# Sorted mixture-of-experts: slots rounded to 64, two experts in the column halves of one tile

## The chip, the cores and the metric

The kernel runs on one core of a Trainium2 chip. The metric is the device time of one execution in microseconds (us). TensorE (PE in the profile) multiplies, VectorE (DVE) and ScalarE (ACT) work on its results, GpSimd (POOL) issues the indirect transfers, SyncE (SP) the plain ones.

## The reference

A chain of four layers on 1024 tokens of 192 channels: two convolution-like attention blocks, a causal attention with a 16-expert feed-forward layer (L2), and a causal attention with a dense feed-forward and an 8-expert layer with one shared expert (L3). The change concerns the two expert layers. All matrix products are in fp32.

```
# L2, 16 experts, top 2; L3 is the same with 8 experts and a shared one
probs = softmax(x @ w_router); vals, idx = top_k(probs, 2); vals /= vals.sum()
for e in range(E):
    gate, up = split(x @ w_gate_up[e], 2)      # 192 -> 2 x 384
    out += combine[:, e] * ((silu(gate) * up) @ w_down[e])   # 384 -> 192
```

## The kernel before

Each of the 1024 tokens has two picks, so 2048 rows go to experts. `route` (L1659) makes the router's logits, takes the top two and their weights, and copies the normed tokens into M. `sort_tokens` (L1765) counts the picks of each expert on TensorE, rounds each expert's count up to a multiple of 128, sums the counts, and gives each pick a slot. GpSimd then scatters the rows of M, one indirect transfer for 128 picks, into a slot table in DRAM that was filled with zeros early in the kernel. While it does so, TensorE runs the shared expert in the second layer and dummy products (`fill`, L198) in the first; the fillers stand in both layers. A slot tile of 128 rows belongs to one expert, so 2048 picks need up to 16 + E - 1 tiles: 31 for 16 experts, 23 for 8. The number is fixed at build; tiles that no expert needs are worked on as well.

`experts` (L1942) walks the slot tiles in a software pipeline. `pipeline` (L1918) unrolls the first and last steps and puts two steps in a loop of the engine's own sequencer; each engine has its own list of jobs with lags in steps, and semaphores tie them together:

- SyncE loads 128 rows (L1969).
- TensorE, in each step: turns the rows of tile s (two transposes, L1991), runs up of tile s-1 (four products of 96 channels by 128 rows against 384 columns, L2001), turns the hidden rows of tile s-2 (three transposes, L2010), and runs down of tile s-3 (three products, L2018). Before up and before down its sequencer reads the tile's expert number from SBUF into a register (`value_load`, L1985), and the weights are addressed by it where they lie.
- ScalarE brings the turned rows to SBUF (L2037), takes SiLU of the gate (L2045) and brings out y (L2051).
- VectorE multiplies SiLU's result with up (L2065) and brings out the turned hidden rows (L2071).
- GpSimd writes y to the picks' places in DRAM with an indirect transfer (L2089).

An fp32 product is two instructions in the trace. The weights of a layer stand in SBUF as `gu` (96 partitions, two channel halves) and `dn` (128 partitions). Part of that room serves the attention ahead as work space, so some experts' weights come late: `dn_loads` during `route` (first layer) or the dense feed-forward (second), `gu_loads` in `sort_tokens` (first) or `route` (second). TensorE waits for all of them once ahead of the pipeline (L2028).

Of the kernel before, what the change touches and what calls it, by code (L numbers as in the profile page):

```python
# [35 lines left out]
SORTED_TILES = {E: PICKS + E - 1 for E in (16, 8)}  # L36
SLOT_TILES = SORTED_TILES[16]

# [171 lines left out]

def dense(nc, out, lhs, rhs, n_rows=(CH, CH), pe=None, chunk_ready=None):
# [80 lines left out]
def empty_slots(nc, env, sp, piece):  # L292
# [3 lines left out]
    sp.dma_start(slots[:, :, 0:C], env.zeros[:, None, :].to_broadcast([P, hi - lo, C])).then_inc(env.slots_zeroed, 16)  # L296
    sp.dma_start(slots[:, :, C:C + 1], env.spare_ids[:, lo:hi, None].bitcast(F32),
# [1083 lines left out]
def causal_project(nc, env, w, rope, inner, late_from, loads, loads_done):  # L1381
# [13 lines left out]
    with stage(nc, env.names) as (block, sem):  # L1395
# [19 lines left out]
        def _(pool):  # L1415
# [5 lines left out]
            if w.pair_xT is not None:  # L1421
                for ip in range(PAIRS):
                    chain(nc.gpsimd.memset(w.pair_xT[CH:CH + 1, ip, 1, :], 1.0))
# [235 lines left out]
def route(nc, env, w, first, later_loads=()):  # L1659
# [5 lines left out]
    with stage(nc, env.names) as (block, sem):  # L1665
# [10 lines left out]
        def _(dve):  # L1676
# [10 lines left out]
            chain(nc.vector.tensor_copy(w.logits[:, :, :], banks[:, 2, 0:TILES * E].rearrange("p (t e) -> p t e", e=E)))  # L1687
# [17 lines left out]
        def _(pool):  # L1705
            pool.wait_ge(normed, 1 if first else 2)
            nc.gpsimd.tensor_copy(w.M[:, :, 0:C], xn[:, :, :]).then_inc(kept, 1)
            pool.wait_ge(kept, 1)
            own_ids(nc, env, w, kept, span(0, TILES), 0)
            pool.wait_ge(kept, 2)  # L1710

        @block.scalar
        def _(act):
            load_function(nc, env, ACT.Exp)
            for p in range(PAIRS):
                for c in range(2):
                    act.wait_ge(turned, 2 * p + c + 1)
                    nc.scalar.activation(xTs[p][0:CH, c, :], banks[0:CH, 3 * p + c, :],
                                         ACT.Identity if first else ACT.Copy,
                                         scale=w.nw2[:, c:c + 1] if first else 1.0).then_inc(xT_ready, 1)  # L1720
# [4 lines left out]
        def _(pe):  # L1725
# [15 lines left out]
            else:  # L1741
                fill(nc, env, 60, 7)
                pe.wait_ge(normed, 1)
                turn_pair(nc, banks, xn, ident, turned, 0, 0)
                pe.wait_ge(normed, 2)
                turn_pair(nc, banks, xn, ident, turned, 1, 3)
# [18 lines left out]
def sort_tokens(nc, env, w):  # L1765
# [3 lines left out]
    banks, E = env.banks, w.experts  # L1769
    with stage(nc, env.names) as (block, sem):  # L1770
# [8 lines left out]
        def _(dve):  # L1779
# [7 lines left out]
            chain(nc.vector.tensor_scalar(w.count[:, :], banks[:, 1, 0:E], float(P - 1), None, ALU.add))  # L1787
            chain(nc.vector.tensor_scalar(w.count[:, :], w.count[:, :], P.bit_length() - 1, None, ALU.logical_shift_right))
# [5 lines left out]
            chain(nc.vector.scalar_tensor_tensor(w.slots[:, :, :], w.first[:, None, :].to_broadcast([P, PICKS, E]), float(P),  # L1794
# [5 lines left out]

            chain(nc.vector.tensor_tensor(w.passed[:, :, :], env.iota[0:1, 0:SORTED_TILES[E], None].to_broadcast([1, SORTED_TILES[E], E]),
                                          end[0:1, None, :].to_broadcast([1, SORTED_TILES[E], E]), ALU.is_ge))
            chain(nc.vector.tensor_reduce(w.owner[:, :], w.passed[:, :, :], AX.X, ALU.add))
            chain(nc.vector.tensor_scalar(w.tile_expert[:, 0:SORTED_TILES[E]], w.owner[:, :], float(E - 1), None, ALU.min))
# [26 lines left out]
        def _(pe):  # L1831
# [10 lines left out]
            if w.shared:  # L1842
                pe.wait_ge(w.experts_loaded, 16 * (len(w.expert_loads) + len(w.last_loads)))
                for ip in range(IMAGES // PAIR):
                    for f in range(NF):
                        if ip > 0:
                            pe.wait_ge(shared_h, NF * (ip - 1) + f + 1)
                        for n in range(2):
                            at = n * EF + f * P
                            ins = dense(nc, banks[:, 2 + n * NF + f, :], lambda k, r: w.gu[0:r, one, k, at:at + P],  # L1850
                                        lambda k, r: w.pair_xT[0:r, ip, k, :])
                        ins.then_inc(shared_up, 1)
                for ip in range(IMAGES // PAIR):
                    pe.wait_ge(shared_h, NF * ip + NF)
                    for half in range(2):
                        if ip > 0:
                            pe.wait_ge(shared_added, 2 * (ip - 1) + half + 1)
                        for t in (2 * half, 2 * half + 1):
                            for f in range(NF):
                                ins = nc.tensor.matmul(banks[:, half, t % 2 * C:(t % 2 + 1) * C],  # L1860
                                                       w.shared_hT[:, ip, f, t * P:(t + 1) * P], w.dn[:, one, f, :],
# [26 lines left out]
def own_ids(nc, env, w, sem, tiles, k):  # L1888


    nc.gpsimd.tensor_copy(w.M[:, tiles, C:C + 1].bitcast(I32), env.pick_ids[:, tiles, k:k + 1]).then_inc(sem, 1)
# [50 lines left out]
def experts(nc, env, w):  # L1942
# [5 lines left out]
    with stage(nc, env.names) as (block, sem):  # L1948
# [8 lines left out]
        slots = w.slots_dram[:, 0:C]  # L1957
# [24 lines left out]
        def _(pe):  # L1982
            def expert_of(i):
                at = slice(i, i + 1) if isinstance(i, int) else bass.ds(i, 1)
                return pe.value_load(w.tile_expert[0:1, at], min_val=0, max_val=w.stored - 1)  # L1985

            def turn(i, par, half):
                pe.wait_ge(x_loaded[par], half * 16 + 16)
                pe.wait_ge(xT_out, i + 1)
                for c in range(2):  # L1990
                    ins = nc.tensor.transpose(banks[0:CH, par, c * P:(c + 1) * P], w.xin[:, par, c * CH:(c + 1) * CH],  # L1991
                                              ident[:, :])
# [35 lines left out]
            pe.wait_ge(w.experts_loaded, 16 * (len(w.expert_loads) + len(w.last_loads)))  # L2028
# [557 lines left out]
```

## Time and profile before

| | us |
|---|---|
| median of 3 runs | 1219.79 |
| lowest and highest run | 1218.36, 1225.13 |
| profiled execution | 1229.74 |
| its span | 1227.7 |

The span is from the first instruction to the last of the profiled execution. Busy time of an engine is the time in which at least one of its instructions is under way; register, branch and semaphore instructions of its sequencer are not in it, and the views name them PEq, PEldq, DVEq and so on.

### The profile page before, as it was taken

The numbers are of one execution on the slowest core, as the hardware profiler recorded it, in microseconds if no ns is written. First come the engines' busy times: TensorE is split into PE (matmuls) and PEld (weight loads), VectorE is DVE, ScalarE is ACT, GpSimd is POOL, SyncE is SP. The second block draws the span as 40 slices with busy tenths as digits, with TensorE's granted clock in tenths as the row PEclk, the third lists the DMA queues.
The fourth block names the chain that finished last, engine by engine and source line by source line (L and its number), as shares of the span: only waits on it lengthen the run. The fifth ranks groups of instructions, "written<-read, shape, count | busy, mean of one in ns | idle before, by whom it ended". The sixth has DMA issues, their size and how long they took to land. (4 is left out here: it accounts for less than half of the span.)

```text
span 1227.7 us, 25009 instructions
## 1 busy us (share of the span) xinstructions
PE 1105.1 (90%) x9522; PEld 772.2 (63%) x9523; DVE 537.1 (44%) x1523; ACT 361.5 (29%) x886; POOL 102.8 (8%) x143
## 2 busy tenths in 40 slices
PE   4999999998898799999998789997899999999994
PEld 2677577766566457655677557775556746756773
DVE  6361336324426227876785012222857832421223
ACT  3123312331422335523541033331135521112221
POOL 2000000000000000000002302221000000050221
PEclk9898989999999889999999799998999999899997
DMA  9010001000100000066007121112620010111113
GB/s 236 5 42 16 1 2 42 12 1 15 41 1 25 1 1 2 2 135 136 2 1 241 40 40 45 51 45 71 161 52 2 2 68 0 40 52 38 46 45 96
DMA packets 42780, 56.86 MB, mean 46 GB/s; under 512 B 17238, under 2 KB 38935, under 8 KB 41563
## 3 DMA queue, kind: packets, MB, share of 16 engines
q1 hardware_dynamic: 31610, 46.98, 14.7%
q0 software_dynamic: 4128, 8.48, 2.1%
q8 instruction: 71, 1.16, 0.4%
q10 hardware_dynamic: 6944, 0.03, 0.4%
q14 instruction: 27, 0.21, 0.1%
HBM read 40.78 MB, written 14.59 MB: 45 GB/s over the span
## 5 line engine op out<-in xcount | busy, mean ns | idle before, releaser
L2001 PE MATMUL banks<-gu,sxT 96*128 x432 | 150.0, 490 | 1.2 <-ACT sxT L2037 1.2
L198 PE MATMUL banks<-mask,ident 128*128 128x256 bf16 x948 | 122.6, 285 | 22.2 <-PEq L91 7.2
L2065 DVE TENSOR_TENSOR h<-sg,banks 128x384 f32<-128x384 f32 x54 | 29.9, 554 | 220.7 <-ACT sg L2045 220.7
L198 PEld LDWEIGHTS banks<-mask,ident 128*128 128x128 bf16 x948 | 94.5, 102 | 46.0 <-issue 30.1
L1309 ACT ACTIVATE work<-banks,nmax 128x128 f32<-128x128 f32 (+1 forms) x288 | 97.1, 422 | 81.7 <-DVE nmax L1340 81.7
L2001 PEld LDWEIGHTS banks<-gu,sxT 96*128 96x128 f32 x432 | 78.5, 192 | 45.2 <-issue 2.5
L1340 DVE TENSOR_REDUCE nmax<-banks 128x2 f32<-128x256 f32 (+1 forms) x144 | 73.7, 552 | 44.4 <-PE banks L1250 41.4
L217 PE MATMUL banks<-xT,weights 96*128 96x512 f32 (+3 forms) x160 | 81.3, 651 | 4.7 <-ACT xT L1479 2.4
L699 ACT ACTIVATE work<-banks 98x1024 f32<-98x1024 f32 (+1 forms) x48 | 49.1, 1023 | 117.1 <-PE banks L545 117.1
L545 PE MATMUL banks<-Q,K 64*98 64x196 f32 (+2 forms) x960 | 73.6, 292 | 9.6 <-ACT work L699 9.5
L545 PEld LDWEIGHTS banks<-Q,K 64*98 64x98 f32 (+1 forms) x960 | 62.3, 171 | 23.8 <-issue 22.6
L1349 DVE COPY work<-banks 128x256 f32<-128x256 f32 (+1 forms) x144 | 73.0, 547 | 2.0 <-PE banks L1261 1.8
L804 DVE TENSOR_REDUCE nmax<-banks 98x4 f32<-98x784 f32 (+1 forms) x48 | 52.6, 1099 | 46.6 <-PE banks L498 46.4
L2089 POOL DMA_INDIRECT picks_out<-y,ids x54 | 51.8, 959 | 222.7 <-ACT y L2051 222.7
L2018 PE MATMUL banks<-dn,ehT 128*128 x324 | 62.0, 327 | 2.0 <-ACT y L2051 1.3
L1261 PE MATMUL banks<-small,work 128*128 128x128 f32 x432 | 60.0, 274 | 0.5
L2045 ACT ACTIVATE sg<-banks 128x384 f32<-128x384 f32 x54 | 26.5, 490 | 109.9 <-PE banks L2001 109.9
L217 PE MATMUL banks<-gu,weights 96*128 96x512 f32 x128 | 56.5, 594 | 2.0 <-ACT gu L1479 2.0
L217 PEld LDWEIGHTS banks<-xT,weights 96*128 96x128 f32 (+3 forms) x160 | 30.6, 201 | 39.6 <-issue 33.8
L498 PE MATMUL banks<-K,Q 64*98 64x196 f32 (+1 forms) x384 | 47.9, 368 | 7.2 <-DVE nmax L804 7.0
L2018 PEld LDWEIGHTS banks<-dn,ehT 128*128 128x128 f32 x324 | 51.3, 190 | 3.1 <-issue 3.1
L1261 PEld LDWEIGHTS banks<-small,work 128*128 128x128 f32 x432 | 49.1, 141 | 3.5 <-ACT work L1309 2.1
(270 smaller groups left out, 1594.0 us busy)
## 6 DMA issues: line engine op xcount, KB each, us to landing
gu<-in_L2f_gu SPq DMA_DIRECT2D x1, 8064.0 KB
xin<-slots SPq DMA_DIRECT2D x54, 96.0 KB, 1.9
slots<-zeros SPq DMA_DIRECT2D x12, 384.0 KB, 3.2
dn<-in_L2f_dn SPq DMA_DIRECT2D x1, 4608.0 KB
gu<-in_L3f_gu SPq DMA_DIRECT2D x1, 4032.0 KB
weights<-in_L_weights SPq DMA_DIRECT2D x2, 1008.0 KB
dn<-in_L3f_dn SPq DMA_DIRECT2D x1, 2016.0 KB
w<-in_L3a_w SPq DMA_DIRECT2D x3, 576.0 KB, 6.8
```

Source lines behind the costliest of these rows:

```text
L198: nc.tensor.matmul(env.banks[:, bank, first:first + 2 * P], env.ident16[:, :], env.mask16[:, :, :], start=True, stop=True)
L217: ins = nc.tensor.matmul(out, lhs(k, rows), rhs(k, rows), start=(k == 0), stop=(k == 1))
L545: ins = nc.tensor.matmul(self.env.banks[0:ck, 4 + hh, at:at + nq], k[r, k0:k0 + ck], q[r, q0:q0 + nq], start=True, stop=True)
L699: nc.scalar.activation(w.PT[0:ck, u % 3, :, :], self.env.banks[0:ck, 4:6, :], ACT.Exp).then_inc(self.exp_ready, 1)
L804: nc.vector.tensor_reduce(w.nmax[0:ck, b % 2, 0:2, :, g].rearrange("p t s -> p s t"), banks[0:ck, near[0]:near[0] + 2, 0:2 * keys].rearran ...
L1261: ins = nc.tensor.transpose(PTb(u)[:, j * (t + 1) + c, :], w.Pr[:, u % 4, j, c * P:(c + 1) * P], ident[:, :])
L1309: ins = nc.scalar.activation(w.Pr[:, u % 4, j, 0:width(t)], S(u)[:, j, 0:width(t)], ACT.Exp, bias=w.nmax[:, u % 4, j:j + 1])
L1340: nc.vector.tensor_reduce(w.nmax[:, u % 4, :], S(u)[:, :, 0:width(t)], AX.X, ALU.max, negate=True).then_inc(max_ready, 1)
L1349: nc.vector.tensor_copy(w.PT[:, u % WEIGH_RING, 0:n, :], PTb(u)[:, 0:n, :]).then_inc(copied, 1)
L2001: ins = nc.tensor.matmul(banks[:, 2 + 2 * par + n, 0:EF], w.sxT[:, par, k, :], w.gu[:, bass.ds(e, 1), k, n * EF:(n + 1) * EF].rearrange("p ...
L2018: ins = nc.tensor.matmul(banks[:, 7, 0:C], w.ehT[:, par, f, :], w.dn[:, bass.ds(e, 1), f, :].rearrange("p o c -> p (o c)"), start=(f == 0) ...
L2089: nc.gpsimd.indirect_dma_start(env.picks_out[:, :], bass.IndirectOffsetOnAxis(ap=w.ids[:, i:i + 1].bitcast(U32), axis=0), w.y[:, i % 2, :] ...
```

## The change

Each expert's count is rounded up to 64 instead of 128. A slot tile of 128 rows holds two groups of 64, each with its own expert: 47 groups in 24 tiles for 16 experts, 39 groups in 20 tiles for 8. Channels are split 128 + 64 instead of 96 + 96, and the last 64 stand twice in a slot row, so that they lie on both partition halves after the transposes. Up's gate and up columns of those 64 channels lie on the two partition halves of the weights. A product's output partitions follow its group: rows 0 to 63 or 64 to 127.

An expert's weights are now one row of 1728 columns on 128 partitions (`W`: 1152 for up, 576 for down). TensorE no longer reads expert numbers. VectorE reads them, two for a tile ahead of each kind of copy, and copies the two experts' weights into fixed buffers, double for even and odd tiles. Its list of jobs is now copy_up(s), hidden(s-1), h_evacuate(s-2), copy_down(s-2); it waits for the weight loads, and TensorE waits for the copies. The experts with late loads are now W[0:8] of 16 and W[0:5] of 9. The shared expert's up runs in `sort_tokens` as 12 products of 128 rows and then 12 of 64 rows in pairs. The router of the second layer adds its bias on VectorE, and its turned tokens, split 128 + 64, take three ScalarE instructions for a pair of images instead of two.

```diff
+GROUP = 64
+GROUPS = {E: (PICKS * P + E * (GROUP - 1)) // GROUP for E in (16, 8)}
+PER_TILE = P // GROUP
-SORTED_TILES = {E: PICKS + E - 1 for E in (16, 8)}
+SORTED_TILES = {E: -(-n // PER_TILE) for E, n in GROUPS.items()}
...
 def sort_tokens(nc, env, w):
...
                         for n in range(2):
-                            at = n * EF + f * P
-                            ins = dense(nc, banks[:, 2 + n * NF + f, :], lambda k, r: w.gu[0:r, one, k, at:at + P],
-                                        lambda k, r: w.pair_xT[0:r, ip, k, :])
+                            nc.tensor.matmul(banks[:, 2 + n * NF + f, :], w.W[:, one, span(n * EF + f * P, P)],
+                                             w.pair_xT[:, ip, 0, :], start=True, stop=False)
+                    for f in range(NF):
+                        for n in range(2):
+                            r = span(n * NARROW, NARROW)
+                            ins = nc.tensor.matmul(banks[:, 2 + n * NF + f, :], w.W[r, one, span(2 * EF + f * P, P)],
+                                                   w.pair_xT[r, ip, 1, :], start=False, stop=True)
...
 def experts(nc, env, w):
...
             def up(i, par, half):
-                e = expert_of(i)
+                pe.wait_ge(up_copied, i + 1)
                 pe.wait_ge(xT_out, i + 3)
                 pe.wait_ge(h_done, i + 1)
-                for k in range(2):
+                for n in range(2):
+                    for j in range(PER_TILE):
+                        q = span(GROUP * j, GROUP)
+                        nc.tensor.matmul(banks[q, 2 + 2 * par + n, 0:EF], w.sxT[:, par, 0, q], w.up[:, par, j, span(n * EF, EF)],
+                                         start=True, stop=False)
+                for j in range(PER_TILE):
+                    q = span(GROUP * j, GROUP)
                     for n in range(2):
-                        ins = nc.tensor.matmul(banks[:, 2 + 2 * par + n, 0:EF], w.sxT[:, par, k, :],
-                                               w.gu[:, bass.ds(e, 1), k, n * EF:(n + 1) * EF].rearrange("p o f -> p (o f)"),
-                                               start=(k == 0), stop=(k == 1))
+                        r = span(n * NARROW, NARROW)
+                        ins = nc.tensor.matmul(banks[q, 2 + 2 * par + n, 0:EF], w.sxT[r, par, 1, q],
+                                               w.up[r, par, j, span(2 * EF, EF)], start=False, stop=True)
...
             def down(i, par, half):
-                e = expert_of(i)
+                pe.wait_ge(down_copied, i + 1)
...
                 for f in range(NF):
-                    ins = nc.tensor.matmul(banks[:, 7, 0:C], w.ehT[:, par, f, :],
-                                           w.dn[:, bass.ds(e, 1), f, :].rearrange("p o c -> p (o c)"),
-                                           start=(f == 0), stop=(f == NF - 1))
+                    for j in range(PER_TILE):
+                        q = span(GROUP * j, GROUP)
+                        ins = nc.tensor.matmul(banks[q, 7, 0:C], w.ehT[:, par, f, q], w.down[:, par, j, span(f * C, C)],
+                                               start=(f == 0), stop=(f == NF - 1))
...
+            def owners(i):
+                at = [slice(PER_TILE * i + j, PER_TILE * i + j + 1) if isinstance(i, int) else bass.ds(i * PER_TILE + j, 1)
+                      for j in range(PER_TILE)]
+                return [dve.value_load(w.group_expert[0:1, a], min_val=0, max_val=w.stored - 1) for a in at]
+
+            def copy_up(i, par, half):
+                dve.wait_ge(gu_done, i + 1)
+                for j, e in enumerate(owners(i)):
+                    ins = nc.vector.tensor_copy(w.up[:, par, j, :], w.W[:, bass.ds(e, 1), 0:UP_PART].rearrange("p o f -> p (o f)"))
+                ins.then_inc(up_copied, 1)
+
+            def copy_down(i, par, half):
+                dve.wait_ge(down_done, i + 1)
+                for j, e in enumerate(owners(i)):
+                    ins = nc.vector.tensor_copy(w.down[:, par, j, :],
+                                                w.W[:, bass.ds(e, 1), UP_PART:EXPERT].rearrange("p o f -> p (o f)"))
+                ins.then_inc(down_copied, 1)
...
-            pipeline(dve, n_tiles, ((hidden, 1), (h_evacuate, 2)))
+            dve.wait_ge(w.experts_loaded, 16 * (len(w.expert_loads) + len(w.last_loads)))
+            pipeline(dve, n_tiles, ((copy_up, 0), (hidden, 1), (h_evacuate, 2), (copy_down, 2)))
```

## Rows read from the trace of the kernel before

**Rows 1.** The page, part 1: busy us (share of the span) and instructions.
```profile
PE 1105.1 (90%) x9522; PEld 772.2 (63%) x9523; DVE 537.1 (44%) x1523; ACT 361.5 (29%) x886; POOL 102.8 (8%) x143
```

**Rows 2.** Busy time in a stretch of the first expert stage: columns in the first line.
```profile
core 0: us, PE busy (x) PEld busy (x) DVE busy (x) ACT busy (x) POOL busy (x), PEclk, DMA share, GB/s
720.00:835.00 115.00, 115.00 (x532) 82.55 (x531) 28.61 (x56) 38.39 (x112) 25.88 (x27) 1.00 0.15 46
```

**Rows 3.** Timeline of TensorE over one tile: start us, us, engine, line, operation.
```profile
762.32 2.75 PE L2001 MATMUL banks<-gu,sxT 96*128 x8
764.90 0.49 PE L2010 MATMUL banks<-small,h 128*128 128x128 f32 x3
765.23 1.14 PE L2018 MATMUL banks<-dn,ehT 128*128 x6
766.21 0.38 PE L1991 MATMUL banks<-small,xin 128*96 128x128 f32 x2
766.42 0.49 PE L2001 MATMUL banks<-gu,sxT 96*128 x1
```

**Rows 4.** Timeline of TensorE in an attention stage.
```profile
480.46 1.13 PE L1228 MATMUL banks<-K,Q 64*128 64x256 f32 x8
481.52 0.41 PE L1243 MATMUL banks<-work,V 128*17 128x128 f32 x8
481.87 0.39 PE L1250 MATMUL banks<-mask,ident 128*128 128x256 bf16 x2
```

**Rows 5.** VectorE by line: ns min/median/max, first and last start; then by group, mean ns.
```profile
L1119 DVE TENSOR_SCALAR K<-hot,small x6: 619/620/629, 14.6 to 17.3; 128x784 f32<-128x784 f32 x6
L919 DVE TENSOR_SCALAR tables<-fxT,small x12: 341/342/343, 17.8 to 20.7; 96x256 f32<-96x256 f32 x12
...
L1349 DVE COPY work<-banks 128x512 f32<-128x512 f32 x72 | 46.0, 680 | 1.8 <-PE banks L1261 1.8
...
L1349 DVE COPY work<-banks 128x256 f32<-128x256 f32 x72 | 27.0, 413 | 0.2
```

**Rows 6.** TensorE's sequencer, expert-number reads: whole run, one read, address steps.
```profile
L1985 PEldq TENSOR_LOAD <-tile_expert x108: 295/305/519, 712.4 to 1208.5; - x108
...
L1985 PEldq FUSED_REGOPS  x2: 46/98/151, 760.5 to 761.0; - x2
L1985 PEldq SEQ_ASSERT  x1: 18/18/18, 761.2 to 761.2; - x1
...
L2018 PEldq FUSED_REGOPS  x3: 46/46/46, 759.5 to 759.8; - x3
```

**Rows 7.** VectorE's engine (timeline) and its sequencer's steps over the same stretch.
```profile
761.51 0.55 DVE L2065 TENSOR_TENSOR h<-sg,banks 128x384 f32<-128x384 f32 x1 [3.01 <-ACT sg L2045]
761.99 0.55 DVE L2071 COPY ehT<-banks 128x384 f32<-128x384 f32 x1
...
L1935 DVEq COMPARE_BRANCH  x1: 56/56/56, 761.8 to 761.8; - x1
L1935 DVEq FUSED_REGOPS  x1: 55/55/55, 762.0 to 762.0; - x1
```

**Rows 8.** Timeline of the second layer's sort stage.
```profile
1071.90 20.85 PE L217 MATMUL banks<-route_xT,gu 96*128 96x512 f32 x48
...
1094.64 0.96 POOL L1897 DMA_INDIRECT slots<-M,slot_index  x1 [0.30 <-issue]
...
1102.69 6.71 PE L198 MATMUL banks<-mask,ident 128*128 128x256 bf16 x60
```

**Rows 9.** Timeline of the end of the second expert stage.
```profile
1207.93 0.56 DVE L2071 COPY ehT<-banks 128x384 f32<-128x384 f32 x1 [0.71 <-PE banks L2010]
...
1210.18 1.24 PE L2018 MATMUL banks<-dn,ehT 128*128 x6 [0.71 <-ACT y L2051]
```

**Rows 10.** Busy time in the first layer's sort stage, columns as in rows 2.
```profile
662.00:674.00 12.00, 10.64 (x103) 9.31 (x104) 5.54 (x22) 0.00 (x0) 4.25 (x5) 0.86 0.86 206
```

**Rows 11.** Timeline of the end of the first layer's sort stage.
```profile
691.38 15.90 PE L198 MATMUL banks<-mask,ident 128*128 128x256 bf16 x131 [0.34 <-issue]
```

**Rows 12.** GpSimd by line: ns min/median/max, first and last start.
```profile
L1891 POOL COPY M<-pick_ids x6: 195/198/1606, 655.9 to 1090.3; 128x4 int32<-128x4 int32 x4, 128x8 int32<-128x8 int32 x2
```

More of the change, by code:

```diff
@@ L208, in turn_pair, with turn_pair_split @@
         ins.then_inc(turned, 1)
+def turn_pair_split(nc, banks, src, ident, turned, pair, first_bank):
+    for c in range(2):
+        for t in range(PT):
+            ins = nc.tensor.transpose(banks[0:(WIDE, NARROW)[c], first_bank + c, t * P:(t + 1) * P],
+                                      src[:, pair * PT + t, c * WIDE:min(C, (c + 1) * WIDE)], ident[:, :])
+        ins.then_inc(turned, 1)
 def dense(nc, out, lhs, rhs, n_rows=(CH, CH), pe=None, chunk_ready=None):
@@ L1686, in _ @@
             dve.wait_ge(logits_done, 1)
-            chain(nc.vector.tensor_copy(w.logits[:, :, :], banks[:, 2, 0:TILES * E].rearrange("p (t e) -> p t e", e=E)))
+            made = banks[:, 2, 0:TILES * E].rearrange("p (t e) -> p t e", e=E)
+            if first:
+                chain(nc.vector.tensor_copy(w.logits[:, :, :], made))
+            else:
+                chain(nc.vector.tensor_tensor(w.logits[:, :, :], made,
+                                              w.router_bias[:, None, :].to_broadcast([P, TILES, E]), ALU.add))
             for t in range(TILES):
@@ L1717, in _ @@
                     act.wait_ge(turned, 2 * p + c + 1)
-                    nc.scalar.activation(xTs[p][0:CH, c, :], banks[0:CH, 3 * p + c, :],
-                                         ACT.Identity if first else ACT.Copy,
-                                         scale=w.nw2[:, c:c + 1] if first else 1.0).then_inc(xT_ready, 1)
+                    if first:
+                        ins = nc.scalar.activation(xTs[p][0:CH, c, :], banks[0:CH, 3 * p + c, :], ACT.Identity,
+                                                   scale=w.nw2[:, c:c + 1])
+                    else:
+                        for r in ((span(0, WIDE),), (span(0, NARROW), span(NARROW, NARROW)))[c]:
+                            ins = nc.scalar.activation(xTs[p][r, c, :], banks[0:(WIDE, NARROW)[c], 3 * p + c, :], ACT.Copy)
+                    ins.then_inc(xT_ready, 1)
             act.wait_ge(margin_ready, 1)
@@ L1769, in sort_tokens @@
     banks, E = env.banks, w.experts
+    n_groups = PER_TILE * SORTED_TILES[E]
     with stage(nc, env.names) as (block, sem):
@@ L1793, in _ @@
             dve.wait_ge(ranked, 1)
-            chain(nc.vector.scalar_tensor_tensor(w.slots[:, :, :], w.first[:, None, :].to_broadcast([P, PICKS, E]), float(P),
+            chain(nc.vector.scalar_tensor_tensor(w.slots[:, :, :], w.first[:, None, :].to_broadcast([P, PICKS, E]), float(GROUP),
                                                  banks[:, 0, 0:PICKS * E].rearrange("p (a e) -> p a e", e=E), ALU.mult, ALU.add))
@@ L1860, in _ @@
                                 ins = nc.tensor.matmul(banks[:, half, t % 2 * C:(t % 2 + 1) * C],
-                                                       w.shared_hT[:, ip, f, t * P:(t + 1) * P], w.dn[:, one, f, :],
+                                                       w.shared_hT[:, ip, f, t * P:(t + 1) * P],
+                                                       w.W[:, one, span(UP_PART + f * C, C)],
                                                        start=(f == 0), stop=(f == NF - 1))
@@ L1888, in own_ids @@
 def own_ids(nc, env, w, sem, tiles, k):
-    nc.gpsimd.tensor_copy(w.M[:, tiles, C:C + 1].bitcast(I32), env.pick_ids[:, tiles, k:k + 1]).then_inc(sem, 1)
+    nc.gpsimd.tensor_copy(w.M[:, tiles, SLOT_ROW:SLOT_ROW + 1].bitcast(I32), env.pick_ids[:, tiles, k:k + 1]).then_inc(sem, 1)
 def scatter_own(nc, env, w, t, k, sem):
@@ L2156, in build @@
         env.above16, env.ones16 = sb("above16", [P, P], BF16), sb("ones16", [P, P], BF16)
-        env.zeros, env.unused = sb("zeros", [P, C]), sb("unused", [P, 1])
-        env.slots = {E: nc.dram_tensor(f"slots_{E}", (n * P, C + 1), F32, kind="Internal").ap() for E, n in SORTED_TILES.items()}
+        env.zeros, env.unused = sb("zeros", [P, SLOT_ROW]), sb("unused", [P, 1])
+        env.slots = {E: nc.dram_tensor(f"slots_{E}", (n * P, SLOT_ROW + 1), F32, kind="Internal").ap() for E, n in SORTED_TILES.items()}
         env.picks_out = nc.dram_tensor("picks_out", ((PICKS + SLOT_TILES) * P, C), F32, kind="Internal").ap()
@@ L2300, in build @@
                 if rope:
-                    pair = lambda at: x.room_gu[:, at * PN:(at + 2) * PN].rearrange("p (c n) -> p c n", c=2)
+                    pair = lambda at: x.room_gu[0:CH, at * PN:(at + 2) * PN].rearrange("p (c n) -> p c n", c=2)
                     w.xT, xT, w.OT = pair(0), pair(2), pair(4)
@@ L2430, in _chunked, with _split, _experts @@
         a[CH, 1] = b
+    return a
+def _split(np, w):
+    a = np.zeros((P, 2, w.shape[1]), np.float32)
+    a[:, 0], a[0:NARROW, 1] = w[0:WIDE], w[WIDE:]
+    return a
+def _experts(np, up, down):
+    a = np.zeros((P, up.shape[0], EXPERT), np.float32)
+    a[:, :, 0:2 * EF] = up[:, 0:WIDE].transpose(1, 0, 2)
+    for n in range(2):
+        a[span(n * NARROW, NARROW), :, 2 * EF:UP_PART] = up[:, WIDE:, span(n * EF, EF)].transpose(1, 0, 2)
+    a[:, :, UP_PART:] = down.reshape(-1, EF // P, P, C).transpose(2, 0, 1, 3).reshape(P, -1, DOWN_PART)
     return a
@@ L2496, in _constants @@
     c["mask"] = np.triu(np.full((P, P), -1e30, np.float32), 1)
-    c["iota"] = np.tile(np.arange(SLOT_TILES + 1, dtype=np.float32), (P, 1))
+    c["iota"] = np.tile(np.arange(SLOT_GROUPS, dtype=np.float32), (P, 1))
     c["rows"] = np.stack([np.arange(P), np.arange(P) + PICKS * P], 1).astype(np.float32)
@@ L2559, in _lay_out @@
     a["L3a_w2"] = i["L3_attn_w_ffn_w2"].T.reshape(FF // P, P, C).transpose(1, 0, 2)
-    a["L3f_wr"] = _chunked(np, i["L3_ffn_W_router"], i["L3_ffn_expert_bias"])
+    a["L3f_wr"] = _split(np, i["L3_ffn_W_router"])
+    a["L3f_rb"] = np.tile(i["L3_ffn_expert_bias"], (P, 1))
     gate = np.concatenate([i["L3_ffn_Wg_r"], i["L3_ffn_Wg_s"]], 0)
```

95 lines of the change are left out of this document (47 added, 48 removed).

## The prediction

> **What bounds the kernel now.** I read the page's totals first: TensorE is busy for 90% of the span, VectorE for 44% [rows 1]. A share of the whole span says nothing of a stage, so the next view is the busy time in a stretch of the sorted-expert stage. There TensorE is busy for 115.00 of 115 us at full granted clock, VectorE for 28.61 [rows 2]. The timeline of one tile then shows what a tile costs: from one tile's up projection at 762.32 to the next at 766.42 is 4.1 us, made of up 2.58 (762.32 to 764.90), hidden transposes 0.33, down 0.98 and input transposes 0.21, each counted from start to start [rows 3]. Nothing but TensorE is late. The 54 tiles (31 in the first expert layer, 23 in the second) take 54 x 4.107 = 221.8 us; 4.107 is 115.00 us over 28 tiles (532 instructions, 19 a tile, [rows 2]), and the chain of waits is an unbroken run of up and down groups. So a tile's price on TensorE, times the number of tiles, is what the change works on.
>
> **Number of tiles.** Rounding to 64 gives (2048 + 16 x 63) / 64 = 47 groups, 24 tiles, and 39 groups, 20 tiles. The counts are fixed at build: 44 tiles instead of 54, 18.5% fewer.
>
> **TensorE's price of a tile.** An up instruction of 384 columns takes 2.58 / 8 = 0.322 us (8 instructions for 4 products: two per fp32 product). The new up has 8 products: four of 128 rows by 64 columns of weights, one pair per column half, and four of 64 by 64, one per quadrant. Run one behind the other they would be 16 x 0.322 = 5.16 us; if pairs and quadrants run side by side they are 4 x 0.322 + 2 x 0.322 = 1.93. The trace of before has no 64-column case, but its neighbours speak: the eight 64-row products of 256 columns take 1.06 us from start to start, where eight in a row would take 8 x 0.215 = 1.72, and eight instructions with 17 columns of weights, in four column strips, take 0.35 to the next group, where eight in a row would take 0.86 [rows 4]. Both kinds run side by side, so I take 1.93. Those same rows show a surcharge when the shape of the products changes: 1.06 - 4 x 0.215 = 0.2 and 0.35 - 2 x 0.107 = 0.14. The new tile changes shape five times, so 0.5 to 1.0 us. Down keeps 0.98 (six half-width products in pairs), the transposes stay. Sum: 0.21 + 1.93 + 0.33 + 0.98 + 0.65 = 4.1 us. TensorE alone would give 44 x 4.1 = 180.4.
>
> **VectorE's new work.** Two up copies of 1152 columns and two down copies of 576 a tile. The nearest rows are SBUF to SBUF scalings: 784 columns every (17.3 - 14.6) / 5 = 0.54 us, 256 columns every 2.9 / 11 = 0.264 [rows 5]; the slope of 0.00052 us a column gives 0.73 and 0.43. The upper end is the rate of copies out of PSUM, 0.27 us more for 256 more columns [rows 5]: 1.35 and 0.75. I take the lower, since the copies have one SBUF source and an SBUF target as the scalings have. Engine time: 2 x 0.73 + 2 x 0.43 + 2 x 0.47 for the product and the evacuation (0.48 apart, [rows 7]) = 3.3 us, below 4.1.
>
> The copies' addresses are the larger cost. Before each copy VectorE's sequencer must read an expert number from SBUF. TensorE does this now, twice a tile, unseen behind its long queue. One such load is an address step of 0.046, the read of 0.310, a step of 0.151 and a check of 0.018, from 760.5 to the check at 761.2 [rows 6]: 0.53 of work and four gaps of some 0.06, 0.76 in all. VectorE's register steps are a little longer (0.055 for the same kind, [rows 7]), so 0.8. Now it is four a tile, 3.2 us, plus four address steps for the copies' sources (about 0.12 each, as TensorE's 759.5 to 759.8 for three, [rows 6]), 0.2 for two new waits, and 0.55 for the counting and branching that the loop has now (761.5 to 762.05, [rows 7]): 4.5 us. These steps run on while the engine works: the branch at 761.8 falls inside the product of 761.5 to 762.06 [rows 7]. But they are in order: the register work for the down copies can't start before the wait for SiLU, nor that for the next up copies before the down copies are sent. What is queued behind the new waits is the hidden product and the evacuation, for which TensorE's transposes and down wait. So the tile takes the longest of TensorE 4.1, VectorE's engine 3.3 and VectorE's sequencer 4.5: **4.5 us**, with TensorE idle for some 0.4. The lower end is 4.1, if the reads are cheaper than TensorE's. The upper end comes below.
>
> Of that read the trace shows 0.295 to 0.519, median 0.305 [rows 6]. The Trainium skill, "DMA: Bandwidth & Descriptors", section "Latency and other measured facts", states a floor of about 600 ns for a tensor_load; by it the tile would take 4.5 + 4 x 0.295 = 5.7 us and the kernel an estimated 1245 us. TensorE's 0.305 stands against that floor, and no run yet shows it on VectorE.
>
> **Steady tiles:** 44 x 4.5 - 221.8 = -23.8 us.
>
> **The shared expert** of the second layer runs on TensorE while the tokens are scattered: 48 instructions in 20.85 us; GpSimd's last scatter is at 1094.64, TensorE's own work ends at 1102.69 and 60 fillers follow [rows 8]. TensorE sets the end. The new split has 24 full instructions and 24 in row pairs: 24 x 0.434 + 12 x 0.434 = 15.6, so -5.0, and the scatter still ends first.
>
> **Ends of the two expert stages.** The last down starts now at 1210.18, held by the evacuation of y; VectorE's last evacuation is at 1207.93 [rows 9]. After the change two loads (1.6) and two copies (0.86) stand between them, 1 us more than now: +2 for both. At the start, two loads and two copies (1.6 + 1.5 us) run beside the input's arrival and its transposes, so I cost them at nothing; without that cover they would cost 3 us a stage.
>
> **At next to nothing:** the router's third activation and the bias (+0.5 in all); at nothing: the owners' larger comparison, behind the scatter; the wider input rows, loaded a tile ahead (without that lead each tile would wait for its transfer); GpSimd's second copy into M. The late weight loads of the first layer grow by 1.3 MB (0.885 MB an expert, 8 late experts, against 4.6 + 1.2 MB). Their DMA burst ends by about 674 at 206 GB/s [rows 10], so it would end some 6 us later; the cover is TensorE's filler block, which runs to 707 [rows 11], and without it the scatter would end those 6 us later. SP's queue keeps its order; POOL's waits are the same, with 10 fewer stores.
>
> **Sum:** -23.8 - 5.0 + 2 + 0.5 = -26 us. The profiled execution took 1229.74 (span 1227.7), 10 above the median of 1219.79; I take a tile's price to be the same in every execution, so the 26 come off the median: **1194**. The break-even is a tile of (221.8 + 2.5) / 44 = 5.1 us.
>
> **Rivals.**
> 1. *The register reads are longer on VectorE.* With the trace's longest read, 0.519, four cost 0.86 more: 5.36 us a tile, 44 x 5.36 - 221.8 - 2.5 = +11.5, 1231: slower. If the steps and gaps beside each read (0.45 us) take a tenth more than the 0.8 has of them, 4 x 0.05 brings it to 5.56 and 1240. It decides from 0.15 us more per read (5.1 - 4.5, over four). For it: nothing here shows VectorE reading a register. Against: the median of TensorE's 108 reads is 0.305. Chance 0.17. The floor in "DMA: Bandwidth & Descriptors" of the Trainium skill, above, is a read as long as this rival needs.
> 2. *The reads hide*, or take less: TensorE's 4.1 binds, -44, 1176. For it: the sequencer runs ahead of the engine. Against: it must stop at every unmet wait. 0.18.
> 3. *The copies run at the PSUM rate:* engine 2.7 + 1.5 + 0.94 = 5.1 us, 44 x 5.14 - 221.8 - 2.5 = +2, 1222, no change. GpSimd's use of SBUF could push the same way: one of its small copies took 1.61 us instead of 0.20 [rows 12], beside an addition of VectorE. Against it: the scalings of rows 5, and 3.3 + 0.96 for a store's issue (GpSimd's step in rows 8) is still below 4.5. 0.10.
> 4. *Each read waits until the engine is empty:* 3.2 + 3.3 = 6.5 us, +62, 1281. 0.05.
> 5. *The change doesn't do what it says:* 64-column products don't run side by side. TensorE then needs 0.21 + 5.16 + 0.33 + 1.96 + 0.5 = 8.2 us, and the shared expert gains nothing: 1360. Rows 4 speak against it. 0.05.
>
> **How the numbers follow.** Forecast 0.45, for tiles of 4.25 to 4.9 us (1183 to 1211, its own range). Faster: forecast and rival 2, 0.63. Same, within 0.5% (6 us, about what a measurement of this kernel can tell from no change): rival 3, 0.10. Slower: rivals 1, 4, 5, 0.27. The range reaches from a TensorE-bound tile, 1174, to the long read, 1240, and leaves out rivals 4 and 5 and the tails.
>
> **What would show it.** Right: a tile of 4.5 us in both stages, TensorE idle before up with the up copy as releaser, eight register reads per two tiles in VectorE's sequencer near 0.3 us, up copies 0.73 apart, up near 2 us. Wrong: TensorE without idle time (rival 2), gaps on VectorE between copies as long as two reads of over 0.5 us (1), copies of 1.3 us (3), or up groups of 5 us (5).

## The result, and the profile after

| | before | after |
|---|---|---|
| median of 10 runs each, same chip | 1227.41 us (1217.04 to 1240.58) | 1188.82 us (1180.70 to 1199.46) |
| ratio, 95% interval | | 0.9687 (0.9628 to 0.9746) |
| profiled execution, span | 1227.7 us | 1186.2 us |

The kernel is 3.1% faster: 38.6 us against the median measured beside it. The forecast was 1194 us, worked from a median of 1219.79. The time lies in the range, but the tile that it came from was not the one forecast, and the gain is half as large again as the 26 us forecast.

A stretch of the first expert stage, and the page's totals (columns as in [rows 2] and [rows 1]):

```profile
720.00:800.00 80.00, 80.00 (x627) 37.52 (x627) 59.46 (x115) 26.82 (x77) 20.60 (x19) 1.00 0.17 53
```
```profile
PE 1061.4 (89%) x9948; PEld 698.2 (59%) x9948; DVE 621.0 (52%) x1680; ACT 351.6 (30%) x848; POOL 97.6 (8%) x133
```

TensorE is busy for 80.00 of 80 us, as it was in [rows 2]. VectorE rises from a quarter of the stretch to 59.46 of 80. A tile has 33 instructions on TensorE, so 627 are 19 tiles of 4.21 us in the mean. TensorE's timeline over one of them (start us, us, engine, line, operation):

```profile
741.07 1.51 PE L2029 MATMUL banks<-up,sxT 128*64 128x384 f32 x8
742.51 0.88 PE L2035 MATMUL banks<-up,sxT 64*64 64x384 f32 x8
743.32 0.55 PE L2043 MATMUL banks<-small,h 128*128 128x128 f32 x3
743.80 1.20 PE L2053 MATMUL banks<-down,ehT 128*64 128x192 f32 x12
744.93 0.44 PE L2019 MATMUL banks<-small,xin 128*128 128x128 f32 x2
745.29 0.54 PE L2029 MATMUL banks<-up,sxT 128*64 128x384 f32 x2
```

From start to start: wide up 1.44, narrow up 0.81, hidden transposes 0.48, down 1.13, input transposes 0.36, together 4.22. There is no idle time before any group. Against the prices in [rows 3] (0.322 us an up instruction, 0.33, 0.98, 0.21), each group costs about 0.15 more than its products. So the 64-column products do run side by side, and five changes of shape cost 0.77 (the runs on the order of the groups, below, test that it is the changes).

VectorE's groups in the same stretch, then its expert-number reads (whole run, then one tile's up reads: ns min/median/max, first and last start):

```profile
L2115 DVE COPY up<-W 128x1152 f32 x38 | 27.2, 757 | 20.5 <-PE banks L2035 11.4 <-issue 9.1
L2121 DVE COPY down<-W 128x576 f32 x38 | 15.8, 458 | 0.0
```
```profile
L2110 DVEq TENSOR_LOAD <-group_expert x176: 297/304/733, 705.9 to 1166.7; - x176
...
L2110 DVEq TENSOR_LOAD <-group_expert x2: 304/304/305, 741.9 to 742.6; - x2
```

The reads take what they take on TensorE ([rows 6]), and a whole read repeats after 0.7 us (0.72 in the trace). VectorE waits 11.4 us of the 80 for TensorE's narrow up products, not the other way round; the other 9.1 us, every second tile's, have no releaser (`issue`): there its own sequencer is still at the reads.

The second layer's sort stage, TensorE and VectorE:

```profile
1055.41 4.17 PE L1890 MATMUL banks<-W,shared_hT 128*128 128x192 f32 x24
1064.71 7.15 PE L1890 MATMUL banks<-W,shared_hT 128*128 128x192 f32 x24 [5.13 <-DVE X L1841]
...
1064.02 1.02 DVE L1841 TENSOR_TENSOR X<-X,banks 128x384 f32<-128x384 f32 x2 [7.17 <-DMA slots<-M,slot_index]
```
```profile
1059.60:1064.00 4.40, 0.00 (x0) 0.00 (x0) 0.00 (x0) 0.00 (x0) 1.74 (x2) 1.00 0.26 90
1064.00:1070.80 6.80, 6.08 (x19) 6.12 (x20) 1.57 (x3) 0.00 (x0) 0.00 (x0) 0.50 0.00 0
```

The shared expert has 24 down products here, 48 instructions in two groups of 24 (where the expectations below speak of 24 and 48 products, these instructions are meant). The first group ends at 1059.6 by the trace. The first addition waits for the first 12 of its instructions alone and starts at 1064.02; the view names the scatter as its releaser, but the kernel has no such wait. In the trace's records of the semaphore that it does wait for, TensorE's signals for the two halves of the group stand at 1063.99 and 1064.12, behind the scatter's last landing at 1063.04. So the signal is late, and not VectorE.

TensorE stands still for 5.1 us, then works at a granted clock of 0.50, the lower of its two levels (1.2 of 2.4 GHz): 7.15 us for what took 4.17. A smaller wait of the same kind stands in the trace of before, where the signals came at 1097.99 and 1098.12 and the scatter's last landing at 1096.84:

```profile
1098.71 4.14 PE L1860 MATMUL banks<-dn,shared_hT 128*128 128x192 f32 x24 [2.06 <-DVE X L1815]
```

**Where the time went.** Stages are taken between the same rows of both timelines: the load of the slots' ids, which opens an expert stage, the first load behind it, and ScalarE's table load at the head of the sort stage.

| stretch | before | after | difference | forecast |
|---|---|---|---|---|
| up to the first expert stage | 708.0 | 705.6 | -2.5 | 0 |
| first expert stage, 31 and 24 tiles | 143.4 | 113.0 | -30.4 | |
| up to the second sort stage | 218.7 | 217.9 | -0.8 | +0.5 |
| second sort stage | 40.1 | 42.7 | +2.7 | -5 |
| second expert stage and end, 23 and 20 tiles | 117.5 | 107.0 | -10.5 | |
| both expert stages: steady tiles | | | -35.3 | -23.8 |
| both expert stages: their ends | | | -5.6 | +2 |

The steady part is 24 x 4.22 + 20 x 4.26 - 221.8; in the second layer most tiles take 4.22 and every fourth 4.40, and TensorE is not quite without idle time there:

```profile
1100.00:1160.00 60.00, 59.65 (x468) 28.25 (x465) 44.72 (x85) 17.45 (x57) 14.37 (x14) 1.00 0.17 50
```

The ends are what is left of -40.9. The +2.7 of the second sort stage is one execution beside one: in the six runs below that leave this stage as it is, it took 39.7 to 42.7 us, so -0.4 to +2.7, and TensorE stood still before the second group for 3.1 to 5.2 us in each. That the forecast gain is missing holds for all of them; its size does not.

The first row is put down to the execution and not to the change. In the first 400 us, where TensorE and VectorE have the same work in every kernel here, the granted clock (third number from the end) was 0.96 in the profiled execution of before, 0.97 in that of after and 1.00 in that of the own_banks run below:

```profile
0.00:400.00 400.00, 361.84 (x4528) 254.44 (x4529) 169.48 (x495) 110.89 (x200) 11.19 (x41) 0.96 0.13 34
```
```profile
0.00:400.00 400.00, 361.42 (x4550) 254.05 (x4554) 170.28 (x497) 112.39 (x201) 11.22 (x41) 0.97 0.13 35
```
```profile
0.00:400.00 400.00, 359.30 (x4616) 251.00 (x4620) 171.36 (x501) 117.35 (x207) 11.04 (x41) 1.00 0.14 35
```

So the experiments below are read by stage first and by ratio second. Each stage time is that of one profiled execution. Ratios are to the kernel before, run on the same chip beside them. Some executions take a per cent or so longer at a lower mean granted clock: the ratios leave them out, the medians do not, and the profiled executions of the down_on_scalar and all_three runs below are such.

### The profile page after: what moved, and what is told of

Same layout as the page of the kernel before. It is cut to its first block and busy times, and to the rows that moved or that the text cites. A ratio compares the mean times of both kernels' runs of the same rounds, so it can differ in the third digit from the quotient of the medians.

```text
span 1186.2 us, 25802 instructions
## 1 busy us (share of the span) xinstructions
PE 1061.4 (89%) x9948; PEld 698.2 (59%) x9948; DVE 621.0 (52%) x1680; ACT 351.6 (30%) x848; POOL 97.6 (8%) x133
## 5 line engine op out<-in xcount | busy, mean ns | idle before, releaser
L2115 DVE COPY up<-W 128x1152 f32 x88 | 62.9, 757 | 89.9 <-issue 69.9
L2029 PE MATMUL banks<-up,sxT 128*64 128x384 f32 x352 | 66.5, 498 | 0.6
L2141 POOL DMA_INDIRECT picks_out<-y,ids x44 | 46.2, 1051 | 190.3 <-ACT y L2084 190.3
L235 PE MATMUL banks<-W,weights 96*128 96x512 f32 x128 | 56.5, 594 | 2.0 <-ACT W L1494 2.0
L2053 PE MATMUL banks<-down,ehT 128*64 128x192 f32 x528 | 52.6, 334 | 2.4 <-DVE down L2121 2.4
L1261 PE MATMUL banks<-work,V 128*17 128x128 f32 x864 | 37.6, 276 | 13.3 <-ACT Os L1335 8.8
L2078 ACT ACTIVATE sg<-banks 128x384 f32<-128x384 f32 x44 | 21.6, 492 | 76.6 <-PE banks L2035 76.6
L235 PE MATMUL banks<-W,w 96*128 96x512 f32 x96 | 41.6, 593 | 0.5 <-ACT W L1634 0.5
```

What stands on the lines that cost most here:

```text
L2029: nc.tensor.matmul(banks[q, 2 + 2 * par + n, 0:EF], w.sxT[:, par, 0, q], w.up[:, par, j, span(n * EF, EF)], start=True, stop=False)
L2053: ins = nc.tensor.matmul(banks[q, 7, 0:C], w.ehT[:, par, f, q], w.down[:, par, j, span(f * C, C)], start=(f == 0), stop=(f == NF - 1))
L2115: ins = nc.vector.tensor_copy(w.up[:, par, j, :], w.W[:, bass.ds(e, 1), 0:UP_PART].rearrange("p o f -> p (o f)"))
```

## The experiments

All are edits of the kernel after the change.

**One expert a tile** separates the rounding from the split of the channels.

```diff
-GROUP = 64
+GROUP = 128
```

> GROUP = 128: slots rounded up to 128 again and one expert a tile, so 31 and 23 tiles; the split 128 + 64 of the channels and the copies by VectorE stay (one up copy and one down copy a tile, two register reads). Theory A, TensorE's work binds and each change of shape costs 0.15 us: a tile has the same products as two half tiles (up 1.29 + 0.65, down 0.97, transposes 0.33 + 0.21 = 3.45) and two changes of shape in place of five, so 3.45 + 0.31 = 3.76 us a tile; 54 x 3.76 = 203 us against 44 x 4.24 = 187 in the kernel after the change: 16 us slower than that kernel, some 22 faster than the kernel before, 1205. Theory B, the rounding alone brings the gain: the time of the kernel before, 1227.

Measured: ratio 0.9859 (0.9817 to 0.9902), median 1203.3 us. The expert stages took 130.8 and 109.6 us. The timeline has tiles of 3.82 us:

```profile
739.63 0.92 PE L2035 MATMUL banks<-up,sxT 64*128 64x384 f32 x4
740.48 0.55 PE L2043 MATMUL banks<-small,h 128*128 128x128 f32 x3
740.87 1.14 PE L2053 MATMUL banks<-down,ehT 128*128 128x192 f32 x6
741.84 0.38 PE L2019 MATMUL banks<-small,xin 128*128 128x128 f32 x2
742.06 1.46 PE L2029 MATMUL banks<-up,sxT 128*128 128x384 f32 x4
743.45 0.92 PE L2035 MATMUL banks<-up,sxT 64*128 64x384 f32 x4
```

Theory A. Wide up now stands beside transposes of its own shape, with 0.22 from the input transposes to it in place of 0.36. The split, with the copies beside it, is worth 20.5 us of the 40.9 in the two expert stages, with no rounding at all; the rounding, added to it, brings the other 20.4. Per tile the rounding costs 0.4 us: the products are as long (3.45), and five changes of shape (0.77) stand in place of two (0.37).

**One more read, and one more copy, in each tile** measure VectorE's slack.

```diff
 def copy_up(i, par, half):
     dve.wait_ge(gu_done, i + 1)
+    owners(i, 1)
...
+    ins = nc.vector.tensor_copy(w.spare[:, par, :], w.W[:, bass.ds(e, 1), 0:UP_PART]...)
     ins.then_inc(up_copied, 1)
```

The first added line is the one_more_read run, the second the one_more_copy run.

> One more register read on VectorE in each tile, its value unused. Theory A, TensorE binds at 4.22 us a tile and VectorE's sequencer needs about 3.8: with 0.72 more it needs 4.5, so the tile takes 4.5 us and the kernel 0.28 x 44 = 12 us more, 1201. Theory B, VectorE's sequencer already binds: the tile takes 4.94 us and the kernel 0.72 x 44 = 32 us more, 1221. Theory C, the sequencer has over 0.7 us to spare: no change.

> One more up copy of 1152 columns on VectorE in each tile, with the register value that is already there, into a spare buffer that nothing reads. Theory A, VectorE's sequencer and its engine run beside each other and the sequencer's chain is the longer: by the one_more_read run the chain is 4.65 - 0.72 = 3.93 us, and this adds one address step and one issue, some 0.1; the engine's 59.46 us in 19 tiles, 3.13 a tile, grow by 0.72 to 3.85. Both stay below TensorE's 4.22: no change, 1189, at most 4 us more. Theory B, the two add up to one chain, so that engine time counts as a read does: 4.65 us a tile as in one_more_read, 1200.

Measured, the extra read: ratio 0.9828 (0.9769 to 0.9886), expert stages 122.6 and 114.6 us; 569 instructions in 80 us are tiles of 4.64 in the mean. The extra copy: ratio 0.9743 (0.9669 to 0.9816), stages 119.1 and 112.5; 590 instructions, 4.47 us in the mean (tiles of 4.22 and 4.79 in turn). In both TensorE now has idle time, all of it before the up products (TensorE's groups, read first):

```profile
L2029 PE MATMUL banks<-up,sxT 128*64 128x384 f32 x140 | 26.6, 496 | 6.2 <-DVE up L2116 6.2
```
```profile
L2029 PE MATMUL banks<-up,sxT 128*64 128x384 f32 x144 | 27.2, 497 | 4.1 <-DVE spare L2116 4.1
```

The read lies between theories A and B and nearer A: five reads make a chain of 4.64, so four make 4.64 - 0.72 = 3.92 if a read adds its whole length, and VectorE has 0.3 us a tile to spare in the mean, not 0.4. For the copy theory A fell, and B gave too much: 0.26 us a tile, where B has 0.43. Engine time doesn't run wholly beside the sequencer's: SiLU's wait holds back the next reads, those hold back the up copies, and TensorE's up waits for the copies. A copy of 0.75 us, placed in that circle, cost 0.26 a tile. That the circle passes through TensorE is read from the releaser; no run isolates it.

**No reads.**

```diff
-return [dve.value_load(w.group_expert[0:1, a], min_val=0, max_val=w.stored - 1) for a in at]
+return [j for j in range(PER_TILE)]
```

> No register reads on VectorE: each tile copies the weights of experts 0 and 1, which are the wrong ones for most tiles; everything else stays. Theory A, TensorE binds: tiles of 4.22 us as before in the first layer's stage; in the second layer's stage the every fourth tile of 4.39 or 4.40 us falls to 4.22, and the span by some 1 us. Theory B, the reads set the tile: the tile falls below 4.2 us and TensorE's busy time is no longer the whole of the stretch before.

Measured in one profiled execution: TensorE busy for 70.00 of 70 us in the first layer's tiles, 4.22 each; in the second layer every steady tile takes 4.22.

```profile
720.00:790.00 70.00, 70.00 (x553) 32.70 (x549) 51.68 (x99) 23.25 (x65) 21.02 (x17) 1.00 0.18 56
```

Theory A: among the steady tiles the reads cost the kernel only the every fourth 4.40. The stages took 112.1 and 105.4 us in place of 113.0 and 107.0, 2.5 less; about 1 of this is the 4.40s, the rest lies in the stages' ends. In the kernel after the change, a read beside such a tile lasts 483 ns in VectorE's sequencer instead of 304:

```profile
L2110 DVEq TENSOR_LOAD <-group_expert x4: 300/310/483, 1110.2 to 1114.0; - x4
```

**Fewer changes of shape**, by order alone, then with the down copies on ScalarE.

```diff
-pipeline(pe, n_tiles, ((turn, 0), (up, 1), (turn_hidden, 2), (down, 3)))
+pipeline(pe, n_tiles, ((turn, 0), (turn_hidden, 3), (down, 4), (up, 1)))
...
-pipeline(dve, n_tiles, ((copy_up, 0), (hidden, 1), (h_evacuate, 2), (copy_down, 2)))
+pipeline(dve, n_tiles, ((copy_up, 0), (h_evacuate, 3), (copy_down, 3), (hidden, 1)))
```

The second run has copy_down as a ScalarE job, with its reads there, and leaves VectorE (h_evacuate, 3), (copy_up, 0), (hidden, 1).

> TensorE's order in a step becomes input transposes, hidden transposes (three steps behind), down (four steps behind), up: the two kinds of transposes stand side by side, and down stands beside the wide up products, which have its shape, so that a tile has three changes of shape in place of five. Theory A, each change costs 0.15 us: a tile takes 3.45 + 3 x 0.155 = 3.92 us, 0.31 x 44 = 13 us less than the kernel after the change, 1175. Theory B, the 0.77 us that a tile takes above its products comes from the starts of the five groups, whatever their shape: 4.2 us a tile, 1189. Theory C, VectorE's sequencer needs 4.2 us too: 1189, but with TensorE idle for 0.3 us a tile.

> The order of the down_beside_up run (three changes of shape a tile), with the down copies and their two register reads moved from VectorE to ScalarE, which is busy for 19 of 60 us there. That run alternated between tiles of 3.92 and 4.70 us. Theory A, VectorE's register reads and copies made the 4.70: now every tile takes TensorE's 3.92, 0.31 x 44 = 13 us less than the kernel after the change, 1176. Theory B, ScalarE's two reads (1.44 us) and copies (about 0.6 us each) now delay the gate or the evacuations: tiles of 4.2 us or more and no gain.

Measured, order alone: ratio 0.9759 (0.969 to 0.9828), stages 115.3 and 107.3, no gain. Tiles alternate between 3.92 and 4.70:

```profile
738.85 1.20 PE L2053 MATMUL banks<-down,ehT 128*64 128x192 f32 x12
739.88 1.46 PE L2029 MATMUL banks<-up,sxT 128*64 128x384 f32 x8
741.26 0.88 PE L2035 MATMUL banks<-up,sxT 64*64 64x384 f32 x8
742.07 0.44 PE L2019 MATMUL banks<-small,xin 128*128 128x128 f32 x2
742.81 0.55 PE L2043 MATMUL banks<-small,h 128*128 128x128 f32 x3 [0.30 <-DVE ehT L2104]
743.55 1.20 PE L2053 MATMUL banks<-down,ehT 128*64 128x192 f32 x12 [0.19 <-DVE down L2121]
```

Theory A has the floor right (3.92 where nothing waits) and the result wrong: VectorE's evacuation and down copies are late every second tile. With the down copies on ScalarE: ratio 0.965 (0.9584 to 0.9716), stages 107.2 and 101.1, which is 11.7 us less than after the change (the interval overlaps that of the change alone, so this too is a profiled gain and not established by the timed runs), and TensorE without idle time, 594 instructions in 70 us:

```profile
730.00:800.00 70.00, 70.00 (x594) 37.37 (x594) 43.50 (x72) 43.99 (x108) 22.64 (x18) 1.00 0.19 57
```

Theory A again, with every steady tile at 3.92. Two changes of shape fewer, with the same groups, take 0.30 us off a tile, and VectorE's chain lies just under TensorE's in the kernel after the change. The Trainium skill, "TensorEngine Tiling (Array Packing)", section "Key Properties", states that changing the tiling mode drains TensorE; the 0.15 us a change agrees.

**The second sort stage**: down products into banks of their own, and the scatter put behind the shared expert.

```diff
-if ip > 0:
-    pe.wait_ge(shared_added, 2 * (ip - 1) + half + 1)
...
-ins = nc.tensor.matmul(banks[:, half, ...
+ins = nc.tensor.matmul(banks[:, 2 * ip + half, ...
```
```diff
 pool.wait_ge(slots_ready, 1)
+if w.shared:
+    pool.wait_ge(shared_added, 2 * (IMAGES // PAIR))
```

> In the second layer's sort stage the down products of the second pair of images go to two PSUM banks of their own (those that the gate products have left) and no longer wait for VectorE's additions of the first pair. Theory A, the stage lost its forecast gain to that wait, 5.1 us in which TensorE stands still because the signal of the first pair's products arrives late (at 1064, after the scatter has landed), and to the half clock behind it (24 products in 7.15 us in place of 4.14): the 48 down products run in one piece of 8.3 us at full clock, and the stage falls from 42.7 to some 35 us, the kernel by 8, to 1181. Theory B, TensorE itself can't go on while the scatter runs: the stage stays within 1 us of 42.7.

> In the second layer's sort stage GpSimd's scatter starts only when the shared expert's last sums are added, so that nothing is scattered beside TensorE's products; the stage must grow by about the scatter's length, 22 us less the 7 of the fillers. Theory A, it is the scatter that holds the signal of the down products back: without it VectorE's addition follows within 0.3 us of the end of the first 12 products, the 48 products are through in under 10 us and the clock stays full. Theory B, TensorE's signal is late whenever it has nothing queued behind: the gap of some 5 us between the two groups of 24 products stays.

Measured, own banks: the stage takes 35.4 us, 7.3 less than in the execution above and 4.3 to 7.3 less than in the six others, as in theory A; ratio 0.966 (0.9614 to 0.9706). That interval overlaps the one of the change alone, so this gain stands in the profiled execution and is not established by the timed runs. TensorE now goes on without the wait, and the first addition is as late as before: its signal comes at 1049.50, some 6 us behind the 12 instructions that it stands for. Near the scatter's end TensorE stops for 1.08 and 0.76 us though no wait is left:

```profile
1041.23 7.18 PE L1888 MATMUL banks<-W,shared_hT 128*128 128x192 f32 x41
1049.49 0.65 PE L1888 MATMUL banks<-W,shared_hT 128*128 128x192 f32 x3 [1.08 <-issue]
1050.90 0.81 PE L1888 MATMUL banks<-W,shared_hT 128*128 128x192 f32 x4 [0.76 <-issue]
...
1049.52 0.55 DVE L1841 TENSOR_TENSOR X<-X,banks 128x384 f32<-128x384 f32 x1 [6.86 <-DMA slots<-M,slot_index]
```

With the scatter behind it (one profiled execution), all 48 instructions run in one piece and each addition follows its group at once:

```profile
1045.14 8.07 PE L1890 MATMUL banks<-W,shared_hT 128*128 128x192 f32 x48
...
1047.40 0.55 DVE L1841 TENSOR_TENSOR X<-X,banks 128x384 f32<-128x384 f32 x1 [0.82 <-PE banks L1890]
```

Theory A: the scatter beside them holds the down products' signal back. It does so only near its end: earlier in the same scatter, ScalarE starts on the up products 1.17 us after the first of them (1052.64 and 1053.81), as it does with no scatter beside them (1042.37 and 1043.54). By what means it does is open. The stage grew to 51.3 us, since the scatter then stands alone; that is 8.6 and not 15 more, as the products are through sooner.

**A shorter filler block, and all three together.**

```diff
-fill(nc, env, 60 if w.shared else 260, 7)
+fill(nc, env, 60 if w.shared else 150, 7)
```

> The first layer's sort stage gets 150 fillers on TensorE in place of 260; the second layer's stays at 60. In the kernel after the change the last scatter is issued at 685.77 and has landed by 690, and the fillers end at 704.8. Theory A, only the fillers set the end of that stage: 110 x 0.107 = 12 us less, 1177. Theory B, something else ends there as late (a weight load): no change. Theory C, the clock is still at half when the tiles start, which gives back up to 4 us of the 12.

> The down_on_scalar, own_banks and short_fill edits together. Each works on a stage of its own, so their savings should add up: 11.6 us from the two expert stages (110.3 + 94.2 us in the kernel after the change, 104.5 + 88.4 in the down_on_scalar run), 7 from the second layer's sort stage, 12 to 16 from the first layer's: 1189 - 32 = 1157. Rival: the earlier stages leave TensorE at a lower clock for the tiles, which gives back some 4 us in each expert stage: 1165.

Measured, short filler: ratio 0.9595 (0.9561 to 0.9629). From the first scatter to the load of the ids 26.4 us in place of 39.4, and the first expert stage keeps its 113.0: theory A. All three: ratio 0.9412 (0.9341 to 0.9483), median 1165.56 us beside 1230.13 for the kernel before, where 1157 of 1227 (0.943) was expected. In its profiled execution the expert stages took 107.2 and 101.3 us, as in the down_on_scalar run, with the tiles at a granted clock of 1.00: the rival did not happen. The second sort stage took 38.5, which is 4.3 less than after the change and not 7. The ratio's interval lies below that of the change alone, so this version beats both kernels.

## Why the prediction was near, and where it failed

- **TensorE's tile.** Forecast 4.1, measured 4.22. The side-by-side products, 1.93 for up, and 0.98 for down hold; the five changes of shape were sized 0.65 and cost 0.77, inside the bounds given (0.5 to 1.0).
- **VectorE's sequencer: the step that failed.** Forecast: 4.5 us a tile, so that it binds and TensorE idles for 0.4. Its terms add up to 4.43. One part was mis-sized: four whole reads take 4 x 0.72 = 2.9, not 3.2. The rest was counted at 1.2 to 1.3 and is, as the remainder of 3.92, about 1.0. That chain lies below TensorE's 4.22, which is rival 2 (chance 0.18), with TensorE never idle in the first layer's tiles and VectorE waiting. The worth of this is 44 x 4.5 - (24 x 4.22 + 20 x 4.26) = 11.5 us. Also failing was the premise that engine and sequencer are two separate limits of which the longer counts: the extra copy cost 0.26 a tile.
- **The copies.** Forecast 0.73 and 0.43, from one start to the next; measured so, 0.68 and 0.37 (the lengths, 0.757 and 0.458, overlap). Rival 3 (PSUM rate) did not happen, nor did rivals 4 and 5, with tiles of 6.5 and 8.2 us.
- **The reads.** Rival 1 did not happen. The floor of about 600 ns that the Trainium skill states ("DMA: Bandwidth & Descriptors", "Latency and other measured facts") is not what VectorE shows: the median of 176 reads is 304 ns, and the measurement decides.
- **The shared expert.** Forecast -5.0 (48 x 0.434 - 15.6 is 5.2), measured +2.7. TensorE's up products did get shorter, by 3.6: from 20.7 us (the start in [rows 8] to its first down product at 1092.58) to 17.1 (1038.28 to 1055.41). Their changes of shape and a start at a granted clock of 0.50 were not counted: in the scatter_after_shared run, which starts at full clock, they take 16.2. The step that failed is "TensorE sets the end": sooner ready, the down products ran into the scatter's last part, stood for 5.1 us where before it was 2.06, and went on at half clock.
- **The ends.** Forecast +2, measured -5.6. The part forecast is there: the last two down groups of the first stage wait 0.69 and 0.52 us for the down copies, where before they waited 0.61 for y. Overlooked was the start: the first layer's first up products now start 4.4 us after the ids' load, not 5.5, and take 1.51 and 0.88 where the first group of before took 4.24, at a granted clock that fell to 0.50 after TensorE had been busy for 0.82 of the 2 us from 711 and 0.47 of the next 1 (a row of before, then one of after, columns as above). The rest of the -5.6 was not decomposed.

```profile
716.00:718.00 2.00, 2.00 (x6) 0.97 (x5) 0.00 (x0) 0.20 (x1) 0.00 (x0) 0.50 0.00 0
```
```profile
710.00:712.00 2.00, 2.00 (x17) 0.64 (x16) 0.73 (x2) 0.62 (x2) 0.00 (x0) 1.00 0.48 131
```

The sum was -26.3 and the spans differ by -41.5, that is by -15.2 more: -11.5 from the tile, -7.6 from the ends, -2.5 and -1.3 from stretches beside the change, +7.7 from the shared expert. The range held because it was drawn to the TensorE-bound tile; the misses partly cancelled. That 1194 lies only 5 us from 1188.82 is luck besides: the median of before, measured beside the change, was 1227.41 and not 1219.79, and 26 us off that would have been 1201.

## What to carry to other kernels

Price a sequencer's chain by laying its steps out start to start, not by adding work, gaps and waits each rounded up, and ask for the second limit just behind: here VectorE lay some 0.3 us under TensorE, so the better order paid only once part of VectorE's work was moved. When a tile gets narrower products, count the changes of shape in its order before counting tiles. A gain beside a transfer ends where the transfer is still running: look at what the earlier work would meet.

## What the runs showed of the hardware

- A change of the products' shape costs TensorE about 0.15 us at full granted clock, as a mean: above products of 3.45 us, five in a tile cost 0.77, three 0.47, two 0.37.
- In the last microseconds of GpSimd's row scatter, the signal of TensorE's finished products came 4.4 us late and more (1059.6 and 1063.99 in the kernel after the change), and TensorE stopped for 1.08 us without a wait (own_banks; in the first layer of the kernel before, the fillers near the scatter's end start after stops of 1.05 and 1.03, at 685.70 and 687.81); without the scatter neither is seen. All of this is from profiled executions.
- GpSimd's issues of the row stores took longer beside VectorE's copies: 1.20 us for one at 745.73, with down copies from 745.64 to 746.47 (ns min/median/max of all, before and after). They are not on the path:

```profile
L2089 POOL DMA_INDIRECT picks_out<-y,ids x54: 958/958/962, 726.4 to 1212.1; - x54
```
```profile
L2141 POOL DMA_INDIRECT picks_out<-y,ids x44: 962/999/1206, 720.8 to 1170.2; - x44
```
